# Two cross-attention layers on one core: batch 0's softmax sums of the second layer from row-maximum scores

### What is the reference?

```python
B, N, C, H = 4, 256, 160, 20      # batches, tokens, channels, heads (8 channels each)
def fq_sym(x):                    # symmetric, 8 bits
    delta = max(max(abs(x)), 1e-8) / 127
    return clip(round(x / delta), -128, 127) * delta
def fq_zero(x):
    delta = max(max(x), 1e-8) / 255
    return clip(round(x / delta), 0, 255) * delta
def attention(x, ctx, Wq, Wk, Wv, Wo, bo, heads):
    q, k, v = fq_sym(x @ Wq), fq_sym(ctx @ Wk), fq_sym(ctx @ Wv)
    ...                           # split into heads
    scores = einsum('bhnd,bhmd->bhnm', q, k) * dh ** (-0.5)
    w = softmax(scores, axis=-1)
    w = fq_zero(w)                # needs the largest weight of all batches and heads
    out = einsum('bhnm,bhmd->bhnd', w, v)
    ...
    return out @ Wo + bo
```

### Which lines change?

For the batches below DIRECT (batch 0 alone) the first pass is dropped in attention 2. VectorE takes the row maxima, multiplies them by the scale into a bias, and ScalarE then takes the exponential of the untransposed scores in place in their banks, one head and one half of the tokens (128x256) at a time, with that bias; its accumulator writes the sum of each row straight into Z. The stages `parts:2,F,0`, `maxturn:2,0`, `exp:2,F,0`, `pv:2,F,0` and `rows:2,0` are gone. Two things move besides. The scaling of q and k ahead of their rounding goes from VectorE to ScalarE for batches 1 to 3 of attention 2, and the copies of `pv:2,T` out of their banks go from ScalarE to VectorE. The list ORDER is written anew from its first line to its last, the first layer included; the diff shows the parts around attention 2's scores and the start of the second pass.

```diff
 MAGIC = 12582912.0
...
+DIRECT = 1
...
-    turn:2,q,0 turn:2,q,1 turn:2,q,2 score:2,0,0-2 peak:2,v score:2,0,3-9 parts:2,F,0 score:2,1,0-9 quant:2,v
-    parts:2,F,1 turn:2,q,3 maxturn:2,0 score:2,2,0-2 exp:2,F,0,0-2 score:2,2,3-4 maxturn:2,1 score:2,2,5 exp:2,F,0,3-4
-    pv:2,F,0,0 score:2,2,6 exp:2,F,0,5 pv:2,F,0,1 exp:2,F,0,6 score:2,2,7 exp:2,F,0,7 pv:2,F,0,2 exp:2,F,0,8
-    score:2,2,8 exp:2,F,0,9 pv:2,F,0,3 exp:2,F,1,0-1 score:2,2,9 pv:2,F,0,4 parts:2,F,2 exp:2,F,1,2-3 score:2,3,0-1
-    quantv:2 maxturn:2,2 pv:2,F,1,0 exp:2,F,1,4 rows:2,0 score:2,3,2-3 pv:2,F,1,1 exp:2,F,1,5-6 score:2,3,4
-    exp:2,F,1,7 pv:2,F,1,2 exp:2,F,1,8-9 pv:2,F,1,3 exp:2,F,2,0 score:2,3,5-6 pv:2,F,1,4 exp:2,F,2,1-2 score:2,3,7-8
...
-    lrow:2,1 exp:2,T,0,0-1 lrow:2,2 exp:2,T,0,2-5 even:2,T,0,0-3 pv:2,T,0,0 exp:2,T,0,6 pv:2,T,0,1 exp:2,T,0,7-9
-    even:2,T,0,4-5 pv:2,T,0,2 even:2,T,0,6-8 pv:2,T,0,3 exp:2,T,1,0-2 even:2,T,0,9 pv:2,T,0,4 exp:2,T,1,3
...
+    turn:2,k,2 turn:2,k,3 quant:2,q round:2,q,0 round:2,q,1 round:2,q,2 round:2,q,3 projv:2,2 projv:2,3 turn:2,q,0
+    turn:2,q,1 turn:2,q,2 score:2,0,0 score:2,1,0 score:2,0,1 peak:2,v score:2,1,1 score:2,0,2 score:2,1,2 score:2,0,3
+    score:2,1,3-5 score:2,0,4 quant:2,v score:2,0,5 score:2,1,6 score:2,0,6-7 score:2,1,7 score:2,0,8-9 score:2,1,8-9
+    score:2,2,0-2 parts:2,F,1 score:2,2,3-4 turn:2,q,3 score:2,2,5 maxturn:2,1 score:2,2,6-9 exp:2,F,1,0-3 parts:2,F,2
+    score:2,3,0-1 maxturn:2,2 quantv:2 pv:2,F,1,0 score:2,3,2-3 exp:2,F,1,4 pv:2,F,1,1 exp:2,F,1,5-7 pv:2,F,1,2
+    exp:2,F,1,8 score:2,3,4 exp:2,F,1,9 pv:2,F,1,3 score:2,3,5 exp:2,F,2,0-1 pv:2,F,1,4 exp:2,F,2,2 score:2,3,6-8
...
+    lrow:2,0 lrow:2,1 exp:2,T,0,0 even:2,T,0,0 exp:2,T,0,1 lrow:2,2 even:2,T,0,1 exp:2,T,0,2-7 even:2,T,0,2-4
+    pv:2,T,0,0 exp:2,T,0,8-9 even:2,T,0,5-6 pv:2,T,0,1 even:2,T,0,7-9 exp:2,T,1,0 pv:2,T,0,2-3 exp:2,T,1,1-2
...
@@ -175,6 +175,11 @@
 def by_chunk(l, b):
 
     return l == 1 or b == B - 1
+
+
+def direct(key):
+
+    return key[0] == 2 and key[1] < DIRECT
 
 
 def summed(key):
@@ -249,6 +254,8 @@
     peak_no = counts(plan, {"peak": 1})
     quant_no = counts(plan, {"quant": 1})
     round_no = counts(plan, {"round": 1})
+    bias_no = counts(plan, {"score": lambda k: int(direct(k))})
+    scale_no = counts(plan, {"round": lambda k: 1 if k[0] == 2 and k[2] else 0})
     parts_no = counts(plan, {"parts": lambda k: 3 if k[1] and k[2] else 1})
     gelu_no = counts(plan, {"gelu": lambda k: int(not by_chunk(*k)), "gate": lambda k: int(by_chunk(*k[:2]))})
     send_q = counts(plan, {"sendq": 1})
@@ -344,6 +351,7 @@
         rawA, rawB = ([raw[r, lo:lo + 3 * D].rearrange("p (i d) -> p i d", i=3)
                        for r, lo in ((slice(0, 128), 0), (slice(0, DB), 3 * D))])
         rawC = raw[0:DC, 6 * D:7 * D]
+        nb = k_rg[:, 9120:9280].rearrange("p (t h) -> p t h", h=H)
         vf = xn
         KX = kx_rg[:, :].rearrange("p (h t) -> p h t", h=H)
         EB = kx_rg[:, 0:4096].rearrange("p (s c) -> p s c", s=RING)
@@ -387,7 +395,8 @@
         kx_in = sem("kx_in")
         peak_in, quant_v = sem("peak_in"), sem("quant_v")
         vq_in = sem("vq_in")
-        round_in = sem("round_in")
+        round_in, scaled_in = sem("round_in"), sem("scaled_in")
+        bias_in = sem("bias_in")
         parts_in = sem("parts_in")
         pads_in = sem("pads_in")
         band_in = sem("band_in")
@@ -1069,7 +1078,7 @@
                       scale=SCALE if a < 2 else qs[:, a - 2, 8:9]).then_inc(*done)
                 elif stage == "pv":
                     a, rnd, b, g = key
-                    if summed(key) and g < G - 1:
+                    if summed(key) and g < G - 1 or rnd and a == 2:
                         continue
                     act.wait_ge(pv_used, pv_no[stage, key] + 1)
                     if summed(key):
@@ -1084,6 +1093,23 @@
                             k = [k for k, m in prev_o1[a % 2].items() if m == n - 1][0]
                             filled(act, *k, 2)
                         copy(outT[a % 2][:, g, :], bank_of(stage, key)[:, 0:N]).then_inc(*release(stage, key))
+                elif stage == "round" and key[0] == 2 and key[2]:
+
+                    a, w, b = key
+                    act.wait_ge(quant_v, quant_no["quant", (2, w)] + 1)
+                    src = (qf if w == "q" else kf)[:, 2 * b:2 * b + 2, :]
+                    i = 3 if w == "q" else 4
+                    A(src, src, ACT.Copy, scale=qs[:, 0, i:i + 1]).then_inc(scaled_in, 1)
+                elif stage == "score" and direct(key):
+                    a, b, u = key
+                    act.wait_ge(bias_in, bias_no[stage, key] + 1)
+                    for k in range(2):
+                        o = bank_of(stage, key, k)
+                        for i in range(2):
+                            t, h = 2 * b + i, 2 * u + k
+                            last = A(o[:, N * i:N * i + N], o[:, N * i:N * i + N], ACT.Exp, bias=nb[:, t, h:h + 1],
+                                     scale=qs[:, 0, 8:9], accum_out=Z[:, t, h:h + 1])
+                    last.then_inc(*release(stage, key))
                 elif stage == "rows":
                     a, b = key
                     copy(Z[:, 2 * b:2 * b + 2, :], p[:, 0:2 * H].rearrange("p (i h) -> p i h", i=2)).then_inc(*done)
@@ -1225,6 +1251,12 @@
                     if a == 3 and w == "q":
                         link(V.memset(pad[:, :, :, DH:DH + 3], 0.0))
                     i = 3 if w == "q" else 4
+                    if a == 2 and b:
+                        dve.wait_ge(scaled_in, scale_no[stage, key] + 1)
+                        V.tensor_scalar(pad[:, :, :, 0:DH], src.rearrange("p t (h d) -> p t h d", h=H), MAGIC, -MAGIC,
+                                        ALU.add, ALU.add).then_inc(round_in, 1)
+                        dve.wait_ge(round_in, n + 1)
+                        continue
                     link(V.tensor_scalar(src, src, qs[:, a - 2, i:i + 1], MAGIC, ALU.mult, ALU.add))
                     V.tensor_scalar(pad[:, :, :, 0:DH], src.rearrange("p t (h d) -> p t h d", h=H), -MAGIC, None, ALU.add
                                     ).then_inc(round_in, 1)
@@ -1295,6 +1327,11 @@
                     else:
                         filled(dve, stage, key)
                         src = bank_of(stage, key).rearrange("p (f w) -> p f w", w=w)
+                    if direct(key):
+                        link(V.tensor_reduce(dst, src, X, ALU.max, negate=True))
+                        V.tensor_scalar(nb[:, 2 * b:2 * b + 2, 2 * u:2 * u + 2].rearrange("p i k -> p k i"), dst,
+                                        qs[:, 0, 8:9], None, ALU.mult).then_inc(bias_in, 1)
+                        continue
                     V.tensor_reduce(dst, src, X, ALU.max, negate=True).then_inc(*release(stage, key))
                 elif stage == "maxrow":
                     a, b = key
@@ -1319,10 +1356,21 @@
                             dve.wait_ge(pv_used, pv_group(e) + 1)
                     V.tensor_scalar(EB[:, r % RING:r % RING + n, :], E[:, i % RING:i % RING + n, :], MAGIC, -MAGIC,
                                     ALU.add, ALU.add).then_inc(rounded, 1)
+                elif stage == "pv" and key[0] == 2 and key[1]:
+                    a, rnd, b, g = key
+                    dve.wait_ge(pv_used, pv_no[stage, key] + 1)
+                    n = prev_o1[0]["out1", (a, b)]
+                    if g == 0 and n:
+                        k = [k for k, m in prev_o1[0].items() if m == n - 1][0]
+                        filled(dve, *k, 2)
+                    V.tensor_copy(outT[0][:, g, :], bank_of(stage, key)[:, 0:N]).then_inc(*release(stage, key))
                 elif stage == "zmin":
                     a = key
                     for b in range(B):
-                        drained(dve, "rows", (a, b))
+                        if direct((a, b)):
+                            drained(dve, "score", (a, b, UNITS[a] - 1))
+                        else:
+                            drained(dve, "rows", (a, b))
 
                     V.tensor_reduce(amr[:, 4 + a:5 + a], Z[:, :, :], XY, ALU.min).then_inc(zmin_in, 1)
                 elif stage == "wmax":
```

More of the change, by code:

```diff
@@ L79 @@
-    pv:2,F,2,0 score:2,3,9 exp:2,F,2,3-6 pv:2,F,2,1 parts:2,F,3 maxturn:2,3 exp:2,F,2,7 pv:2,F,2,2 exp:2,F,2,8-9
-    rows:2,1 pv:2,F,2,3 exp:2,F,3,0-2 pv:2,F,2,4 exp:2,F,3,3-4 pv:2,F,3,0 exp:2,F,3,5 pv:2,F,3,1 exp:2,F,3,6-8
-    pv:2,F,3,2 exp:2,F,3,9 pv:2,F,3,3-4 rows:2,2 rows:2,3 zmin:2 wmax:2 parts:2,T,0 parts:2,T,1 ctxk:3 lrow:2,0
-    lrow:2,1 exp:2,T,0,0-1 lrow:2,2 exp:2,T,0,2-5 even:2,T,0,0-3 pv:2,T,0,0 exp:2,T,0,6 pv:2,T,0,1 exp:2,T,0,7-9
-    even:2,T,0,4-5 pv:2,T,0,2 even:2,T,0,6-8 pv:2,T,0,3 exp:2,T,1,0-2 even:2,T,0,9 pv:2,T,0,4 exp:2,T,1,3
@@ L84 @@
[L84 to L103, removed]
@@ L104 @@
-    gate:1,1,1 down:1,0 gate:1,1,2 norm:5,2 gate:1,1,3-4 out3:3,3 gate:1,2,0-1 gelu:1,2 gate:1,2,2 rstd:5,3 xn:5,3
```

(49 more changed lines are left out.)

8 lines of the change are left out of this document (added).

### What did one profiled run look like?

How to read it: one execution, slowest core, us unless ns; L and a number is a source line. 1 busy time by engine, 2 the same in 40 slices (tenths; PEclk the granted TensorE clock), 3 DMA queues, 4 the chain that set the end, 5 groups by cost and what they waited for, 6 DMA issues and landing times.

```text
span 560.4 us, 10440 instructions
## 1 busy us (share of the span) xinstructions
PE 444.8 (79%) x3929; PEld 314.7 (56%) x3929; DVE 328.6 (59%) x694; ACT 312.4 (56%) x519; POOL 64.8 (12%) x153
## 2 busy tenths in 40 slices
PE   4775868687999798897647878667778588689997
PEld 2543546455568587887414323324357566468987
DVE  6479727795437363335999553266675781664432
ACT  7810654256783636633305869789994167785221
POOL 8160000000000052122000000000101500000000
...
GB/s 102 109 122 194 46 132 53 95 72 103 5 75 2 94 2 3 1 1 89 1 1 1 1 1 2 1 1 1 2 2 1 1 2 1 1 2 2 13 12 25
...
## 3 DMA queue, kind: packets, MB, share of 16 engines
...
## 4 chain that ended last, share of the span: by engine, by line
PE 47%; DVE 28%; ACT 12%; issue 8%; DMA 3%; POOL 1%; SPq 1%; ACTq 0%; DVEq 0%; POOLq 0%
ACT E L1068 8%; DVE k_rg L1298 8%; DVE mx L1298 7%; PE bank L943 6%; PE bank L944 6%; PE bank L887 5%; PE bank L955 4%; PE bank L880 3%; PE bank L849 2%; PE bank L912 2%; PE bank L832 2%; PE bank L705 2%; PE bank L761 2%; PE bank L706 2%; PE bank L841 2%
## 5 line engine op out<-in xcount | busy, mean ns | idle before, releaser
L1068 ACT ACTIVATE E<-bank,qs 128x1024 f32<-128x1024 f32 (+1 forms) x120 | 109.7, 1000 | 14.6 <-PE bank L832 8.5
L1298 DVE TENSOR_REDUCE mx<-bank 128x4 f32<-128x1024 f32 (+1 forms) x60 | 58.7, 1035 | 20.1 <-PE bank L800 20.1
L1298 DVE TENSOR_REDUCE k_rg<-bank 128x4 f32<-128x1024 f32 (+1 forms) x60 | 59.1, 1041 | 13.4 <-PE bank L786 10.6
L471 POOL TENSOR_SCALAR ve<-mv 128x2 f32<-128x2 f32 x24 | 6.4, 268 | 454.4 <-DVE mv L1144 454.3
L1068 ACT ACTIVATE E<-bank 128x1024 f32<-128x1024 f32 (+1 forms) x60 | 49.3, 884 | 11.7 <-PE bank L841 7.7
L1035 ACT COPY Q<-bank 128x768 bf16<-128x768 bf16 x28 | 22.6, 807 | 47.5 <-PE bank L761 47.3
L943 PE MATMUL bank<-hA,F1A 128*128 128x256 f32 x160 | 48.0, 380 | 0.2 <-ACT hB L1008 0.2
L944 PE MATMUL bank<-hB,F1B 96*128 96x256 f32 x160 | 47.7, 378 | 0.0
L1320 DVE TENSOR_SCALAR kx_rg<-E 128x1024 bf16<-128x1024 f32 (+1 forms) x60 | 35.3, 602 | 17.6 <-ACT E L1068 16.7
L832 PE MATMUL bank<-Q 32*128 32x256 bf16 x320 | 30.2, 327 | 11.9 <-ACT E L1068 8.6
L761 PE MATMUL bank<-identb,Q 128*128 128x128 bf16 x280 | 27.0, 265 | 15.2 <-DVE Q L1251 8.1
...
## 6 DMA issues: line engine op xcount, KB each, us to landing
...
```

Of the source, the lines that this page charges most:

```text
L1068: A(E[:, i % RING:i % RING + n, :], src, ACT.Exp, scale=SCALE if a < 2 else qs[:, a - 2, 8:9]).then_inc(*done)
L1298: V.tensor_reduce(dst, src, X, ALU.max, negate=True).then_inc(*release(stage, key))
```

### How fast was the old version?

| | before |
|---|---|
| median of three runs | 563.1 us (559.83 to 564.46) |
| the profiled execution's own time | 562.38 us |
| its span | 560.4 us |
| busy: PE / DVE / ACT | 79% / 59% / 56% |

### What was expected?

The prediction took VectorE as the limit beside the first maxima, ScalarE in the later exponentials and second pass. It summed 563 - 9 (first pass) - 5 (second pass) = 549 us, range 540 to 558.

### Faster or slower?

New time over old: 0.9889, so faster.

The changed kernel takes 555.7 us (median of four runs, 554.82 to 556.88) against 563.8 us of the kernel before, which had a fourth run here. The ratio is 0.9889, with a 95% interval of 0.9846 to 0.9933: faster by 1.1%. The two medians are 8.1 us apart; the ratio and its interval put the gain at 6.3 us, between 3.8 and 8.7. The forecast was 549 us with 540 to 558 as the range, so the direction and the range held, but the gain was 8.1 us by the medians where 14 were forecast.

The account below looks back on a forecast made before the run.

Parts of the forecast that it names:

- VectorE's row maxima leave ScalarE idle: First pass, second layer's self-attention: beside batches 0 and 1's maxima, VectorE busy 19.73 of 20 us, ScalarE 1.60.
- the ten bias products: First pass: a small second VectorE operation in ten units, about 0.25 us each, charged as 2.5 us against the gain.
- The price of a direct 128x256 exponential: First pass, ScalarE: estimated 0.5 us each from a 390 ns copy plus bias and accumulator; forty take 20 us.
- The rival: First pass: accumulating exponentials cost about 1 us, held banks stall VectorE, first layer worsens; 568 us, no separate chance given.
- the first pass, 9 us forecast: Second layer's self-attention: ten units at 1.475 us removed, 14.8 us, less 2.5 and 3 us charged; net 9 us.
- The 3 us for the later start: First pass: batch 1's exponentials come behind all batch 2's scores and begin later; 3 us charged, allowing for less contention.
- The second pass, 5 us forecast: Self-attention's second pass: twenty 390 ns copies leave full ScalarE for VectorE, 7.8 us at most; 5 us counted for rounding conflicts.

### Why the direction was right and the size was wrong

**What was right.** The forecast was that VectorE's row maxima leave ScalarE idle, and that batch 0's exponentials, moved there, cost next to nothing. ScalarE's busy time from 280 to 300 us rose from 1.60 to 16.84 us, while VectorE stayed full (19.73 and 19.61 of 20 us). The twenty maxima of the first two batches took 26.2 us where they took 23.6; these 2.6 us are about what the ten bias products add, for which 2.5 us were charged. The price of a direct 128x256 exponential had been taken as 0.5 us with its accumulator; it is 0.54 us from start to start. The rival, that an exponential with its accumulator costs about 1 us and the time ends at 568 us, did not happen: with the accumulators left out, the first pass took 80.3 us, as against 80.0 with them. A bias product was taken as 0.25 us and took 0.23.

**The main cause of the result.** Sums of batch 0 taken straight from the scores remove ten transposed units from among the row maxima, and the maxima then run with less waiting: from first to last the forty maxima took 64.5 us and now take 59.2. With batch 0's first pass put back and everything else of the change kept, they took 64.9 us and the kernel 561.6 us against 555.7; with the direct sums of batch 0 alone in the kernel before, they took 59.4 us and the kernel 558.6 us against 562.9. So the direct sums are worth 4.3 to 5.9 us by the medians, most of the 8.1 us (4.4 to 4.7 of 6.3 by the ratios to the kernel before).

**Where the size failed: the first pass, 9 us forecast, 4.3 to 5.9 measured.** The first pass is the stretch from the first score matmul to the smallest softmax sum. The term took batch 0's ten transposed units out of it at the mean rate of its later part, 59 us / 40 = 1.475 us each, less 3 us for a later start of the other batches' exponentials and 2.5 us of bias products. That mean is no price of a unit, and this is the step that failed. The stretch also holds two batches of maxima on VectorE, and 23 of the forty units stood ahead of the last of these, so taking ten of them away leaves the maxima. The first pass is the row of maxima (48.8 us of work that the change doesn't touch, plus waits and small operations) and then a tail of 20.1 us before and 20.3 us after. What could be had among the maxima were mainly their waits: 12.4 us before, 6.3 us now. The tail did not shorten, since seventeen transposed units stand behind the last maximum in both lists. The 3 us for the later start were never seen as such. The opposite order was run: with batch 1's exponentials among batch 2's maxima and batch 2's among batch 3's, the maxima waited 14.2 us and the kernel took 564.0 us. But TensorE's granted clock was 0.50 from 340 to 360 us there, against 0.94 in the changed kernel, so whether the order itself or the slower TensorE made that loss is open, and so is the true price of the late start.

The Trainium skill's page "VectorE: DVE Perf Modes" (The perf-mode tier table) says that a reduction has only the slowest mode, whatever its source. The maxima here read 1024 fp32 elements a row from PSUM and took 1.22 us each before and after the change; no run here tried another type or source.

**The second pass, 5 us forecast, 1 to 2 measured and not clear of none.** Twenty copies moved from ScalarE to VectorE were valued at 5 of their 7.8 us, since ScalarE was full. With the copies put back on ScalarE alone the kernel took 557.5 us against 555.7, with intervals that overlap. The step that failed is that relieving the fullest engine would pay nearly in full. ScalarE's work in this pass fell from 56.5 us (of 65.3) to 52.4 (of 67.2), and what it was relieved of became idle time: it now waits 4.4 us for TensorE in the output projection. VectorE had 43.8 us of work and has 49.6, a copy takes 419 ns there instead of 390, and it waits 2.7 us for products ahead of its copies. TensorE's waits for rounding did not grow (2.9 us before, 3.0 now), so it is not shown that the copies hold up the products; TensorE itself was slower in this trace, with a granted clock of 0.64 where it had 0.74.

**What was left out.** The forecast counted nothing for the new list outside the changed stages. In the traces the first pass of cross-attention takes 38.9 to 40.4 us with the new list and 42.6 to 44.1 us with that of before, 2 to 5 us gained there. Against that, the first score came at 274.6 us before and at 275.5 to 278.8 us in the kernels after, the one with the old list (276.1) among them, so that is not the list's doing alone. The scaling of q and k that moved to ScalarE was not run by itself. By the medians everything beside the direct sums comes to 1.3 us, which is not clear of none (batch 0 put back, 561.6 against 562.9 us, ratio 0.9973 with an interval of 0.9928 to 1.0019) up to 3.8 us (8.1 less the 4.3 of the direct sums alone). The runs do not divide it more closely among the copies, the scaling, the list and the first layer.
